# A transformer layer on eight cores: strided token shares, routed experts, and projections issued between attention steps

### What does this kernel compute?

```python
xn = _layernorm(x)
x = x + _L0_attn_ref(xn, Wq, Wk, Wv, Wo, bo) + _L0_ffn_ref(xn, ...)

# attention: q, k, v = xn @ Wq, xn @ Wk, xn @ Wv, split in 16 heads of 64
scores = jnp.einsum('bhqd,bhkd->bhqk', q, k) / np.sqrt(HD)
attn = jax.nn.softmax(jnp.where(causal, scores, -jnp.inf), axis=-1)
ctx = jnp.einsum('bhqk,bhkd->bhqd', attn, v)      # then ctx @ Wo + bo

# feed-forward: xf is all 16,384 tokens
scores = jax.nn.sigmoid(xf @ gate_w.T + lb_bias)
topw, topi = jax.lax.top_k(scores, 2)
topw = topw / (topw.sum(-1, keepdims=True) + 1e-08)
for e in range(8):
    m = topi == e
    wmean = (topw * m).sum() / jnp.maximum(m.sum(), 1)   # over all tokens
    y = _mlp(xf, gate[e], up[e], down[e])                # 1024 -> 512 -> 1024, SiLU
    out = out + jnp.where(m.any(-1)[:, None], y * wmean, 0)
out = out + _mlp(x, shared_gate, shared_up, shared_down) # inner width 1024
```

### Which lines change?

The kernel is written anew. What differs:

- **Share of the tokens.** A core works on one sequence only and owns 32 tokens of every 128 of it. It makes K and V of all 8,192 tokens of that sequence. The queries come in four groups of 512; group b meets 16b full key tiles and 9 units that together make up its diagonal (two short key tiles share one unit). That is 132 units for each pair of heads, 1,056 in all.
- **Attention step.** A step takes two units. K and V are read by TensorE straight from rings in SBUF, without copies. The two heads' products with V go to the two halves of the columns of the array, and the row sums are matmuls of their own with 32 columns of ones, four to the width of the array. The products of a step are issued after the scores of the next.
- **Filler.** After each step, pieces of other work are issued, at a pace given by estimated costs: during group b, statistics, K, V and Q of group b+1; during the last group, the statistics of the other sequence, the router, the shared and routed experts and 12 of the 16 tiles of the output projection. No barrier of all engines is left between the stages.
- **Experts.** Each token's row is scattered to the slots of its two experts; 39 blocks of 128 slots run, each with the weights of one expert, gathered by index, and the rows come back by a gather. Transposes of activations are made by DMA.
- **Layer norm** is folded into K and V: the weights are centred, and the factor 1/std is applied when the products leave PSUM.

```diff
...
+def att_units(b):
+    diag = [[(16 * b, 0, 512, 0)]]
+    for j in range(1, 8):
+        w = 512 - 32 * j
+        diag.append([(16 * b + j, 32 * j, w, 0), (16 * b + 16 - j, 512 - 32 * j, 32 * j, w)])
+    diag.append([(16 * b + 8, 256, 256, 0)])
+    return [[(kt, 0, 512, 0)] for kt in range(16 * b)] + diag
...
+    def stats(key):
+        nonlocal x2_free, st_free
+        s, c = key
+        xi = xc_at[key]
+        f = fbank()
+        last = None
+        for half in range(2):
+            t_sq = ac(lambda a, half=half: a.activation(
+                x2c[:, :], xc[xi][:, half * 2048:(half + 1) * 2048], AF.Square),
+                xc_tok[key], x2_free)
+            def mmx(e, half=half):
+                for k in range(2):
+                    for g in range(4):
+                        dc = 2 * g + half if k == 0 else None
+                        if k == 0:
+                            ins = e.matmul(psF[f][32 * g:32 * g + 32, :], wst[:, dc * 32:dc * 32 + 32],
+                                           xc[xi][:, dc * 512:dc * 512 + 512],
+                                           start=(half == 0), stop=False, skip_group_check=True)
+                return ins
+            def mmq(e, half=half):
+                for g in range(4):
+                    ins = e.matmul(psF[f][32 * g:32 * g + 32, :], wsq[:, :],
+                                   x2c[:, g * 512:g * 512 + 512],
+                                   start=False, stop=(half == 1), skip_group_check=True)
+                return ins
+            pe(mmx, xc_tok[key], t_const)
+            x2_free = last = pe(mmq, t_sq)
...
+    def kv(c):
+        nonlocal kv_i
+        key = (0, c)
+        xi = xc_at[key]
+        stores = []
+        for hf in range(2):
+            bi = kv_i % 3
...
+            for h4 in range(4):
+                f = fbank()
+                def mm(e, f=f, hf=hf, h4=h4):
+                    for dc in range(8):
+                        o = hf * 4096 + dc * 512 + h4 * 128
+                        ins = e.matmul(psF[f][:, :], w_sb[0][:, o:o + 128],
+                                       xc[xi][:, dc * 512:dc * 512 + 512],
+                                       start=(dc == 0), stop=(dc == 7))
+                    return ins
+                tk = pe(mm, t_w[(0, hf)], xc_tok[key])
+                tk = dv(lambda v, f=f, bi=bi, h4=h4: v.tensor_tensor(
+                    kvb[bi][:, h4 * 512:h4 * 512 + 512], psF[f][:, :], rb[c % 2][:, :], ALU.mult),
+                    tk, t_rb[c], kv_free[bi])
+                ffree(f, tk)
+                yield 1.8
...
+            for j in range(4):
+                f = fbank()
+                def mm(e, f=f, hf=hf, j=j):
+                    for dc in range(8):
+                        o = hf * 4096 + dc * 512
+                        ins = e.matmul(psF[f][:, :], xc[xi][:, dc * 512 + j * 128:dc * 512 + j * 128 + 128],
+                                       w_sb[1][:, o:o + 512],
+                                       start=(dc == 0), stop=(dc == 7))
+                    return ins
+                tp = pe(mm, t_w[(1, hf)])
+                tk = ac(lambda a, f=f, bi=bi, j=j: a.activation(
+                    ap(kvb[bi], j * 128, [512, 4], [1, 128]), ap(psF[f], 0, [128, 4], [1, 128]),
+                    AF.Copy, scale=rstd[:, 4 * c + j:4 * c + j + 1]), tp, t_rstd[c], kv_free[bi])
+                ffree(f, tk)
+                yield 1.8
...
+    def gate_up_act(fg, fu, tg_i, hout, tg_tok, tu_tok, h_free):
+        t_t = ac(lambda a: a.activation(tg[tg_i][:, :], psF[fg][:, :], AF.Tanh, scale=0.5),
+                 tg_tok, tg_free[tg_i])
+        t_a = dv(lambda v: v.scalar_tensor_tensor(ag[tg_i][:, :], tg[tg_i][:, :], 1.0, psF[fg][:, :],
+                                                  ALU.add, ALU.mult), t_t)
+        ffree(fg, t_a)
+        t_h = dv(lambda v: v.tensor_tensor(hout, ag[tg_i][:, :], psF[fu][:, :], ALU.mult),
+                 t_a, tu_tok, *h_free)
+        ffree(fu, t_h)
+        tg_free[tg_i] = t_h
+        return t_h
...
+    def load_rw(n):
+        if n >= NBLK:
+            return
+        j = blocks[n]
+        w = 1 + (j >= NA)
+        for k in range(3):
+            t_rw[(n, k)] = dma("gpsimd", f"ld_rw{w}{k}", lambda g, k=k, j=j, w=w: g.indirect_dma_start(
+                out=rw[w][k][:, :], out_offset=None, in_=ew_d[k][:, :],
+                in_offset=bass.IndirectOffsetOnAxis(ap=widx[:, j:j + 1], axis=0),
+                bounds_check=NE * 128 - 1, oob_is_err=False), t_widx, *rw_free[w][k])
+            rw_free[w][k] = []
...
+    def routed():
+        nonlocal tg_n
+        n = rst["n"]
+        rst["n"] += 1
+        j = blocks[n]
+        w = 1 + (j >= NA)
+        xi = n % 3
+        ff, tp = [], []
+        for k in range(2):
+            f = fbank()
+            def mm(e, f=f, k=k):
+                for dc in range(8):
+                    ins = e.matmul(psF[f][:, :], xT[xi][:, dc * 128:dc * 128 + 128],
+                                   rw[w][k][:, dc * 512:dc * 512 + 512],
+                                   start=(dc == 0), stop=(dc == 7))
+                return ins
+            tp.append(pe(mm, t_xT[n], t_rw[(n, k)]))
+            rw_free[w][k].append(tp[-1])
+            ff.append(f)
+            if k == 0:
+                yield 1.8
+        xT_free[xi] = tp[1]
+        load_xT(n + 3)
+        t_h = gate_up_act(ff[0], ff[1], tg_n % 2, hr[n % 2][:, :], tp[0], tp[1], [hr_free[n % 2]])
+        tg_n += 1
+        t_hT = dma("sync", f"ld_hT{n % 2}", lambda e: e.dma_start_transpose(
+            out=ap(hT[n % 2], 0, [128, 4], [1, 128]), in_=hr[n % 2][:, :]), t_h, hT_free[n % 2])
+        hr_free[n % 2] = t_hT
+        yield 1.8
+        if rst["pend"]:
+            yield from routed_down()
+        rst["pend"] = (n, j, w, t_hT)
...
+        def hop1():
+            for g in range(4):
+                box["a"] = dma("sync", f"h1_{si}", lambda e, g=g: e.dma_start(
+                    out=r_d[si:si + 1, 512 * g:512 * g + 512], in_=rs_sb[si][32 * g:32 * g + 1, :]), tr)
+            at["rs_free"][si] = box["a"]
...
+        seen = set()
+        for k, u in enumerate(us):
...
+            def mmc(e, k=k, u=u):
+                for (kt, c0, w, off) in u:
+                    pi = piece_of(b, hp, kt // 16)
+                    for h in range(2):
+                        ins = e.matmul(psC[64 * h:64 * h + 64, c0:c0 + w],
+                                       vring[pi % RING][:, (kt % 16) * 128 + 64 * h:(kt % 16) * 128 + 64 * h + 64],
+                                       pt[ptis[k]][:, h * 512 + off:h * 512 + off + w],
+                                       start=(first and k == 0), stop=False, skip_group_check=True,
+                                       tile_position=(0, 64 * h))
+                return ins
...
+        def mmr(e):
...
+            for k, u in enumerate(us):
+                for (kt, c0, w, off) in u:
+                    for h in range(2):
+                        g = 2 * k + h
+                        ins = e.matmul(psR[32 * g:32 * g + 32, c0:c0 + w], ones[:, 0:32],
+                                       pt[ptis[k]][:, h * 512 + off:h * 512 + off + w],
+                                       start=(first and not (b == 0 and k == 1)), stop=False,
+                                       skip_group_check=True, tile_position=(0, 32 * g))
+            return ins
...
+    def superstep(b, hp, us, first, last):
+        n = at["n"]
+        ptis = [(n % 2) * 2 + k for k in range(len(us))]
...
+            def mms(e, k=k, u=u):
+                for (kt, c0, w, off) in u:
+                    pi = piece_of(b, hp, kt // 16)
+                    for h in range(2):
+                        ins = e.matmul(psS[k][:, h * 512 + off:h * 512 + off + w],
+                                       kring[pi % RING][64 * h:64 * h + 64, (kt % 16) * 128:(kt % 16) * 128 + 128],
+                                       qb_[b % 2][64 * h:64 * h + 64, hp * 512 + c0:hp * 512 + c0 + w],
+                                       start=True, stop=True, tile_position=(64 * h, 0))
+                return ins
+            t_s.append(pe(mms))
...
+        for k, u in enumerate(us):
+            wd = sum(x[2] for x in u)
+            te = ac(lambda a, k=k, wd=wd: a.activation(
+                ap(pt[ptis[k]], 0, [512, 2], [1, wd]), ap(psS[k], 0, [512, 2], [1, wd]),
+                AF.Exp, scale=0.125, bias=-EXP_SHIFT), t_s[k])
+            at["s_free"][k] = te
...
+        finish_units()
+        at["pend"] = (b, hp, us, first, last, ptis, toks)
+        at["n"] += 1
+        run_due()
+        ring_fill()
...
+    def attention(b, fill, total):
+        steps = list(steps_of(b))
+        pace = total / len(steps)
+        debt = 0.0
+        for hp, us, first, last in steps:
+            superstep(b, hp, us, first, last)
+            debt += pace
+            while debt > 0:
+                c = next(fill, None)
+                if c is None:
+                    debt = 0.0
```

(220 more changed lines are left out.)

2110 lines of the change are left out of this document (927 added, 1183 removed).

### Where does the old version spend its time?

The page is one execution under the profiler, slowest core; times in us unless marked ns, Lnnn a source line. Parts: engine busy times, 40 slices in busy tenths (PEclk is TensorE's granted clock), DMA queues, the critical chain, the costliest instruction groups (busy, mean ns, idle before and its releaser), DMA issues.

```text
span 5657.4 us, 61277 instructions; the slowest of 8 cores (5634.2 to 5657.4 us)
## 1 busy us (share of the span) xinstructions
PE 3356.8 (59%) x15270; PEld 1362.4 (24%) x15270; DVE 2118.6 (37%) x8296; ACT 1870.5 (33%) x1962; POOL 385.1 (7%) x602
## 2 busy tenths in 40 slices
PE   2232233266666666665555555555555559999998
PEld 1111111033333333311111111111111123333333
DVE  4545544333333333133333333333333323333334
ACT  2233333212111111255555555555555511111110
POOL 0000000112222212100000000000000000000000
PEclk6555555578888788888888888888888879999998
DMA  2222222312111111211111111111111042222202
GB/s 30 30 37 34 34 38 38 60 46 49 48 48 47 47 46 48 82 34 35 35 35 35 35 35 35 35 35 35 35 35 35 1 104 31 37 33 35 38 8 75
DMA packets 116553, 227.17 MB, mean 40 GB/s; under 512 B 10752, under 2 KB 82432, under 8 KB 114176
## 3 DMA queue, kind: packets, MB, share of 16 engines
q0 software_dynamic: 113920, 214.88, 18.9%
q1 hardware_dynamic: 2304, 8.39, 0.4%
HBM read 269.13 MB, written 46.43 MB: 56 GB/s over the span
## 4 chain that ended last, share of the span: by engine, by line
PE 31%; issue 8%; DVE 7%; DVEq 7%; ACT 4%; DMA 1%; POOL 0%; POOLq 0%
PE psS L1031 6%; PE psCV L972 6%; PE psD L1279 5%; PE psGx L1231 5%; PE psUx L1238 5%; ACT pt L1048 3%; DVEq L997 3%; DVEq L1007 2%; PE psS L1099 2%; DVE vst L1017 1%; DVE ctx_tm L1125 1%; PE psO L1373 1%; DVE kst L1009 1%; DVE qst L1013 1%; DVE rl_sb L1119 1%
## 5 line engine op out<-in xcount | busy, mean ns | idle before, releaser
L1048 ACT ACTIVATE pt<-psS,nshift_col 128x1024 bf16<-128x1024 f32 x1088 | 1212.3, 1114 | 976.1 <-PE psS L1034 948.9
L972 PE MATMUL psCV<-pt,vst 128*128 128x512 bf16 x2176 | 723.3, 417 | 298.4 <-issue 292.0
L1031 PE MATMUL psS<-qst,kst 64*128 64x512 bf16 x1088 | 462.4, 425 | 524.7 <-DVE vst L1017 495.9
L1009 DVE COPY kst<-kring 128x128 bf16 x1088 | 212.1, 195 | 978.7 <-PE psS L1034 639.6
L1034 PE MATMUL psS<-qst,kst 64*128 64x512 bf16 x1088 | 462.6, 425 | 0.0
L972 PEld LDWEIGHTS psCV<-pt,vst 128*128 128x128 bf16 x2176 | 211.2, 98 | 691.1 <-issue 653.5
L1253 ACT ACTIVATE sg<-psGx 128x512 bf16<-128x512 f32 x160 | 95.5, 597 | 822.7 <-PE psUx L1238 822.7
L640 PE MATMUL psV<-wv_sb,xnp 128*128 128x260 bf16 x2304 | 286.9, 278 | 122.4 <-DVE vev L658 122.2
L1279 PE MATMUL psD<-wd,h_sb 128*128 128x512 bf16 x1280 | 302.5, 378 | 63.7 <-DVE h_sb L1261 56.6
L1031 PEld LDWEIGHTS psS<-qst,kst 64*128 64x128 bf16 x1088 | 102.2, 94 | 980.6 <-DVE vst L1017 872.0
L1231 PE MATMUL psGx<-xn_own,wg 128*128 128x512 bf16 x1280 | 304.3, 381 | 56.3 <-DMA wd<-edwT 50.5
(11 more groups left out here) (147 smaller groups left out, 3696.7 us busy)
## 6 DMA issues: line engine op xcount, KB each, us to landing
vring<-v_spill POOLq DMA_DIRECT2D x16, 2340.0 KB, 19.2
kring<-k_spill POOLq DMA_DIRECT2D x16, 2304.0 KB, 9.3
xch<-x_fm POOLq DMA_DIRECT2D x32, 1024.0 KB, 11.2
v_spill<-vev POOLq DMA_DIRECT2D x288, 65.0 KB, 1.9
xpch<-x_pfx POOLq DMA_DIRECT2D x18, 1024.0 KB, 8.6
k_spill<-kev POOLq DMA_DIRECT2D x144, 128.0 KB, 2.0
out_acc<-x_own POOLq DMA_DIRECT2D x16, 512.0 KB, 14.1
wg<-egwT POOLq DMA_DIRECT2D x8, 1024.0 KB, 11.3
```

The costliest lines, as they stand in the source:

```text
L972: ins = t.matmul(bass.AP(psCV[h], P3R["t_pc"], [[1024, 128], [1, 512]]), vst[b4][:, h * 65:h * 65 + 128], pt2[b4][:, h * 512:(h + 1) * 512 ...
L1009: v.tensor_copy(kst[b3][:, :], bass.AP(kring[rb], P3R["v_rk"], [[PFX, 128], [1, 128]]))\
L1031: t.matmul(psS2[sbank][:, 0:512], kst[b3][0:64, :], qst[b3][0:64, :], start=True, stop=True, tile_position=(0, 0))
L1048: s2.activation(pt2[b4][:, :], psS2[sbank][:, :], AF.Exp, scale=0.125, bias=nshift_col[:, :])
```

### What were the times without the change?

| what | value |
|---|---|
| time, median of 3 runs | 5802.1 us (5660.02 to 5839.75) |
| profiled execution: its span, slowest core | 5657.4 us |
| spans of the 8 cores | 5634.2 to 5657.4 us |
| PE busy | 3356.8 us (59%), 15,270 matmuls |
| ACT busy | 1870.5 us (33%) |
| DVE busy | 2118.6 us (37%) |
| POOL busy | 385.1 us (7%) |
| mean granted TensorE clock | 0.797 to 0.801 of full speed |

### Did it help?

The kernel now needs 48.5% less time.

The kernel takes 2,921.9 us (median of four), 0.5147 of the time before (95% interval 0.512 to 0.5174). Forecast were 2,130 us, with at most 2,560.

The account below looks back on a forecast made before the run. The prediction took the order of stages to bound the old kernel, and TensorE or ScalarE each new step. 1,800 us of steps, 200 of start, 30 of last tiles and 100 of waits gave 2,130 us, range 1,900 to 2,560.

Parts of the forecast that it names:

- the direction: Whole kernel: predicted faster, with chance 0.97, against 0.01 for the same and 0.02 for slower.
- the cost of a step: Attention with filler: an estimated 3.3 us for each of 544 steps, 1,800 us in all.
- The products with V and the row sums do run side by side: Attention: if these pair up like the score matmuls, a unit takes 2.5 passes and 1,056 units 600 us.
- the term for waits: DMA transposes, gathers by index and row-sum round trips on in-order queues: 100 us allowed for waits.
- 200 for the start: First group's K, V and Q before any attention, with the first loads: about 200 us.
- 30 for the last tiles: Last output projection tiles, at the end of the kernel: 30 us added.
- 1,620 were summed up: TensorE over the whole kernel: some 960 us outside attention, 600 for units, plus statistics, about 1,620 us.
- idle parts of TensorE and ScalarE that could not meet because of barriers: Old kernel: stage order bounds it; in attention's 2,050 us ScalarE is busy for 1,137 and TensorE for 1,194.
- Its rival without overlap: Whole kernel if nothing overlapped: 3,240 us of TensorE, 1,450 of ScalarE, over 1,100 exposed transfers, 5,900 us; chance of slower 0.02.

### Why the time halved, and why it did not fall to the forecast

**The main cause of the halving is that the stages themselves became shorter, not that they overlap.** With all filler issued ahead of attention instead of between its steps, the new kernel still takes 3,133 us. The interleaving is worth 211 of the 2,737 us gained (5,658 to 2,922). Stage by stage, in the new kernel without interleaving against the old one: statistics, router, K, V and Q 1,013 against 2,373 us; attention 1,110 against 2,165; experts and projection 937 against 1,119.

- *Attention, 1,055 us less.* About 730 of them are the price of the copies: the old kernel with its copies of K, Q and V made only once took 4,930 us, and its attention 1,435 instead of 2,165. What is left is not taken apart by a run.
- *Statistics, router, K, V and Q, 1,360 us less.* The largest part, and no run separates the changes that brought it. TensorE sat idle there for more than half of the old time (1,118 us busy of 2,373), and the old trace says what it waited for, first of all the router (L522, 416 and 106 us), whose sums VectorE made by small operations on 128 tokens at a time. The new router works on 4,096 tokens at a time, and TensorE waited for it once, 61 us. From the old kernel's waits of PE, 0 to 2,373 us:

```profile
PE psSC L522 <- DVE wmt L513: 416.3, 112, 3.8
PE psSum L720 <- DMA xpch<-x_pfx: 232.0, 17, 49.5
PE psT L433 <- ACT srow L367: 167.0, 28, 6.0
...
PE psSC L522 <- DVE mm_sb L517: 106.0, 16, 14.8
```

- *Experts and projection, only 182 us less*, although the experts' passes on TensorE (matmuls of 512 columns) fell from 3,840 to 1,704. TensorE's busy time in the whole stage fell from 973 to 530 us, but its idle time rose from 146 to 407. More than half of what the fewer products saved was given back as waits.

**Right in the prediction:** the direction, and, in part by luck, the cost of a step. It put 3.3 us on an attention step, averaged over all 544, without deriving it from its terms (1.1 us of TensorE for the step itself and 1.6 of filler, 2.2 of ScalarE). A steady step with one piece of filler takes 3.25, and the first three groups, 312 steps, took 1,067 us, 3.4 each. But the step's own matmuls take 1.42 us, and its two exponentials 1.85. The products with V and the row sums do run side by side on the array, as the scores did before: four products with V take 0.55 us and four row sums 0.33, where four passes one after another take 0.92 (half of a piece).

**The step that failed** is the term for waits: beside 1,800 us for the steps, 200 for the start and 30 for the last tiles, the prediction allowed 100 us in all for DMA transposes, gathers and the round trips of the row sums on in-order queues, and so forecast 2,130 us. In the last group alone the loads of the filler cost nearly four times that. There its matmuls wait for data that a DMA brings shortly before they are due: transposed activations, gathered expert weights, and two loads that the allowance did not name, the rows of x and a partial sum that was stored just before. TensorE takes its instructions in order, so behind each such wait stand the next attention steps: after a wait of 22 us for a transpose, ScalarE had been without scores for 26 us. In the middle of the last group TensorE sat idle for 358 of 1,100 us. With those loads made once and reused, and every matmul kept, that stretch took 714 us and the kernel 2,553 instead of 2,922 us. So 369 of the 792 us that the forecast missed are these waits, well over the allowance; with the transposes alone made once it took 2,749 us, so they are 173 of them, and they cost their own waits only, since the waits for the other loads stayed.

The stretch became 386 us shorter: some 310 of them are idle time and some 70 are busy time of the same matmuls, because a wait also costs clock: the granted clock was 0.82 with the loads and 0.97 without. Eight products of 512 columns took 3.57 us right behind a wait of 22 us; a few steps later the next instruction began 1.83 us after eight of the same had started. These are the two levels of 1.2 and 2.4 GHz. The Trainium skill, "TensorE: Matmul & The Clock Gate", section "HAM oscillation — how this bites in real kernels", describes this: a wait for a DMA between groups of matmuls makes the next group start cold. The trace here agrees, with the 3.57 against 1.83 us.

**The rest of the miss**, some 420 us, is in four places, each smaller. (Against 3.3 us a step and the terms for the start and the last tiles, the kernel was 93 us over in the start, 37 in the first three groups, 207 in the front, 480 in the middle and 74 in the end of the last group; less the 100 allowed, that is the miss.)

- *The front of the last group* took 290 us for 25 steps, where 3.3 us a step would give 83. One cause is a queue: the loads of the other sequence stood behind the whole scatter on GpSimd, and TensorE waited 68 us for one of them. The other is a wrong cost: the router's chain on VectorE was entered as nearly free, so only few attention steps were issued beside it and TensorE waited 61 us for its sums. With the scatter spread over the statistics and the router's cost corrected, these waits fell to 21 and 3 us, but the time only by 61 us (2,861, one execution): a wait for a transpose grew by 26 us and one for exponentials by 29.
- *The start* before the first attention step took 293 us, not 200.
- *The end* took 170 us; its 20 steps and the last tiles were put at 96. TensorE waits 46 us there for the contexts of earlier groups and 20 for the last one.
- *TensorE's busy time* came out at 2,034 us where 1,620 were summed up. Part of that is the lower clock, and part the step's own matmuls, 1.42 us and not 1.1; why these take longer no run shows. The 3.3 us a step had room for it while the filler was 1.6 us a step. The middle of the last group has more filler: 1,704 passes of the experts at 0.229 us and 188 steps at 1.42 are an estimated 657 us of TensorE, 3.5 a step. Without the loads it took 714 / 188 = 3.8.

With the loads made once and the front spread together the kernel took 2,500 us, so some 370 us of the miss are not removed by these two edits; they lie in the other three places and in the front, which still took 263 us, and were read from windows, not tested one by one.

**The prediction's reasoning was off in one more point**: it started from idle parts of TensorE and ScalarE that could not meet because of barriers. But a step alone is held by ScalarE's two exponentials, about 1.85 us, and with a piece of filler of 1.83 us it takes 3.25. So interleaving saves 0.4 us in a step, some 230 us in 544 steps, near the 211 measured. The prediction's own numbers bound it as low: 2.2 alone, 1.6 of filler and 3.3 together leave 0.5. Its rival without overlap, 5,900 us, came from all matmuls at half the clock, ScalarE's work behind them and 1,100 us of exposed transfers, a term that no row gave; without the interleaving the kernel took 3,133 us.

### What carries over to other kernels?

Before counting on overlap, work out what a step costs alone, what the filler costs alone and what both cost together; the difference, times the steps, is all that interleaving can bring. Work that is put into another engine's in-order stream must have its data there when its turn comes: a transpose, gather or stored-and-reloaded sum that arrives after its turn stops the host loop with it. What follows, and no run here tried, is to issue such loads several pieces ahead. Give every piece, those on other engines too, its real cost. Fewer products shorten a stage by less than TensorE saves when the loads that they need become the chain.

### What did the runs show of the hardware?

- Exponentials of 128x1024 last 1,113 to 1,117 ns each when each waits for its scores, as in the old kernel. Queued back to back they come closer: in the old kernel with its copies made once, 1,088 of them kept ScalarE busy for 1,106 us, 1.02 us each. In the new kernel one lasts 1,024 ns in the median, and with the filler issued ahead of attention 16 queued ones took 14.81 us, 0.93 us each. The new instruction has a constant in place of the old one's column of shifts (nshift_col); that this makes it shorter is not shown by a run of its own:

```profile
2700.00 14.81 ACT L1136 ACTIVATE pt<-psS 128x1024 bf16<-128x1024 f32 x16
```

- A DMA transpose holds SyncE's queue while it is issued: 1.2 us in the median for 128x1024 and 128x512, 5.9 us for 512x1024, and at most 20.9, 24.4 and 23.5 us.
- All 90 transposes stand on SyncE. The Trainium skill, "DMA: Bandwidth & Descriptors", section "DMA Transpose (X-bar)", says that a plain DMA transpose can be issued from the Sync and Scalar engines only; the trace shows them on SyncE and no run tried ScalarE.
